# A field-pair interaction kernel: four pairs of fields transposed by VectorE and DMAs instead of TensorE

## The chip, the core and the metric

The kernel runs on one core of a Trainium2 chip. The core has five engines that run side by side: TensorE (PE, matmuls), VectorE (DVE), ScalarE (ACT), GpSimd (POOL) and SyncE (SP, which here only issues DMAs). The metric is the device time of one execution in microseconds (us), lower is better.

## What is computed

32 embedding tables of 64 columns, a batch of 512, and for each of the 496 pairs of fields a 64x64 matrix:

```python
e = jnp.stack([tbl_0[ids[:, 0]], ..., tbl_31[ids[:, 31]]], axis=1)     # (512, 32, 64)
row, col = np.triu_indices(32, k=1)
z = jnp.einsum('bni,oni,bno->bn', e[:, row], kernel, e[:, col])        # (512, 496)
h = jnp.concatenate([z, dense_ctx], axis=1)
h = jnp.maximum(h @ W_top1 + b_top1, 0.0)
h = jnp.maximum(h @ W_top2 + b_top2, 0.0)
y = h @ W_top3
```

## The kernel before

All matmuls want the embeddings transposed: 64 dimensions on the partitions, the batch of 512 in the free dimension. Two fields make a *pair* of 128 partitions, and `e_pair` holds the 16 pairs. Pairs 0 to 2 are looked up by one-hot matmuls. The 13 others (3 to 15) are gathered by POOL (L380), 104 indirect DMAs, eight per pair in the order of the pairs, each of 128 rows of 64 values. They land in `rows` with the batch on the partitions. `transpose` (L560) then has PE turn four blocks of 128x128 per pair into PSUM, and ACT copies the result into `e_pair` (L429) and counts `e_done`. For every second pair ACT also makes rearranged copies (`mix`, L431), and SP builds `e_quad` tiles out of two pairs by eight DMAs (`build_quad`, L339).

The work itself is a list of 124 *couples* (numbers 0 to 123). For a couple PE makes two matmuls against a block of `kernel_t` (L644), which the trace shows as four records; DVE multiplies the result in PSUM by `e_pair` or `e_quad` (L544), one operation of 128x1024. PE may be three couples ahead of DVE (`T_RING`). Groups of couples are then summed over partitions by PE (L599, eight records per group). Up to couple 67 a group has two couples and PE sums two groups at a time, behind every fourth couple. From couple 68 on ("quads") a group has four couples, POOL first adds its halves (L389, two additions per group, 26 in all), and PE sums one group behind every fourth couple, beginning behind couple 81. Four groups are left for a last burst. Three dense layers end the kernel.

Pair q is used from couple `FIRST_OF[q]` on: pair 10 from 46, 11 from 57, 12 from 68, 13 from 80, 14 from 92, 15 from 105. PE's order is written out by hand. `TRANSPOSE_AFTER` puts the transposes of a pair three couples ahead of the last moment: those of pairs 11, 12, 13, 14 and 15 stand behind couples 53, 64, 76, 88 and 101. In the trace, PE's runs of matmuls begin with couple 47 at 97.46 us, 51 at 102.95, 55 at 109.22, 63 at 120.20, 67 at 126.48; DVE's products of couples 47 to 50 begin at 98.64.

SP is one queue. It loads `kernel_t` in groups of eight couples, load g holding couples 8g to 8g + 7. Load g waits until PE has done couple 8(g - 2) - 1, since three groups fit into `k_sb`. Between the loads stand the quad builds, and behind load 10 the weights.

Of the kernel before, what the change touches and what calls it, by code (L numbers as in the profile page):

```python
# [8 lines left out]
F32, I32 = mybir.dt.float32, mybir.dt.int32  # L9
# [3 lines left out]
P = 128  # L13
BATCH, FIELDS, EMBED = 512, 32, 64
DENSE, HID1, HID2 = 16, 512, 256
NB = BATCH // P
PAIRS = FIELDS // 2
# [7 lines left out]
ONEHOT_AT = [0, 1, 2]  # L25
# [144 lines left out]

LEAD_FROM, LEAD = 8, 3
TRANSPOSE_AFTER = {-1: [0, 1, 2, 3]}
for _q in range(4, PAIRS):
    TRANSPOSE_AFTER.setdefault(FIRST_OF[_q] - 1 - (LEAD if _q >= LEAD_FROM else 0), []).append(_q)

# [28 lines left out]
    return [slot if slot >= PAIRS else 4 * (q // 4) + slot for _, slot, _ in MIXED_BANKS[m]]  # L206


def tower(nc, ids, ids_in_rows, id_spread, row_number, tables, kernel_t, consts, w1, dense_t, b1, w2, b2, w3, y):
    ctx = ExitStack()  # L210
    with ctx:
        def sb(name, shape, dt=F32):
# [5 lines left out]
        def sem(name):  # L218
            return ctx.enter_context(nc.semaphore(name))
# [32 lines left out]

        table_rest = [prod[0:TABLE_P, 1 + i, :] for i in range(len(ONEHOT_AT))]
        table_last = [prod[0:TABLE_P, 1 + len(ONEHOT_AT) + i, 0:BATCH].bitcast(BF16) for i in range(len(ONEHOT_AT))]

        def upper_half(numbers):
            return numbers.bitcast(BF16).rearrange("p (n two) -> p n two", two=2)[:, :, 1]
# [62 lines left out]
        def load_table(engine, j):  # L320
            rows_of = tables[ONEHOT_FIELDS[j]].rearrange("(p k) e -> p k e", p=TABLE_P)
            for part in TABLE_PARTS:
                engine.dma_start(table[part, j], rows_of[part]).then_inc(table_arrived[j], 16)

        def wait_for_addition(engine, d):
            engine.wait_ge(added, 2 * (d + 1))

        @block.sync
        def _(sp):
            sp.dma_start(idx[:], ids).then_inc(ids_arrived, 16)  # L330
            sp.dma_start(spread, id_spread).then_inc(spread_arrived, 16)
            sp.dma_start(row_numbers[:], row_number).then_inc(numbers_arrived, 16)

            sp.wait_ge(ids_arrived, 16)
            for j in range(2, ONEHOTS):
                load_table(sp, j)
                if j == 3:
                    sp.dma_start(const[:], consts).then_inc(const_arrived, 16)
            def build_quad(n):  # L339


                sp.wait_ge(e_done, max(2 * n + 2, ONEHOT_AT[-1] + 1))
                for i in range(4):
                    for h in range(2):
                        rows_in = slice(64 * (i % 2) + 32 * h, 64 * (i % 2) + 32 * h + 32)
                        sp.dma_start(e_quad[32 * i:32 * i + 32, 2 * n + h, :],
                                     e_pair[rows_in, 2 * n + i // 2, :]).then_inc(quad_built[n], 16)

            built = 0
            for g in range(K_GROUPS):  # L350
                while g >= K_RING and built < QUADS and FIRST_OF[2 * built + 1] <= K_GROUP * (g - K_RING + 1):
                    build_quad(built)
                    built += 1
                if g < K_EARLY:

# [36 lines left out]
        def _(act):  # L392
# [31 lines left out]
            def embed(q):  # L424
                if q in ONEHOT_AT:
                    act.wait_ge(onehot_used, ROW_CHUNKS * (ONEHOT_AT.index(q) + 1))
                else:
                    act.wait_ge(transposed, GATHERED_AT.index(q) + 1)
                nc.scalar.copy(e_pair[:, q, :], e_ps(q)).then_inc(e_done, 1)  # L429

            def mix(q):  # L431

                octet, second = divmod(q // 2, 2)
                act.wait_ge(e_done, q + 1)
                if second:
                    halves = (((upper, q - 1), (lower, q)), ((upper, q), (upper, q - 1)))
                else:
                    halves = (((upper, q), (lower, q - 1)), ((lower, q - 1), (lower, q)))
                for i, (above, below) in enumerate(halves):
                    slot = 2 * second + i  # L440
                    if octet:
                        act.wait_ge(prod_done, MEETS_MIXED[octet - 1][slot] + 1)
                    for to, (half_of, pair) in ((upper, above), (lower, below)):
                        nc.scalar.copy(e_pair[to, PAIRS + slot, :], e_pair[half_of, pair, :]).then_inc(mixed_done, 1)  # L444
# [30 lines left out]
        def _(dve):  # L475
# [44 lines left out]
            for k in range(NC):  # L520
                q, kind, n, h = COUPLES[k]
                g = GROUP_OF[k]
                within = k - GROUPS[g][0]
                if k == 0 or k == FIRST_OF[q]:
                    dve.wait_ge(e_done, q + 1)
                if kind == QUAD and n >= quads:
                    dve.wait_ge(quad_built[n], 8 * 16)
                    quads = n + 1
                if within == 0 and g >= P_RING // 2:
                    dve.wait_ge(summed, g - P_RING // 2 + 1)  # L530
                if within == 2 and QUAD_GROUPS.index(g) >= H_RING // 2:
                    wait_for_addition(dve, QUAD_GROUPS.index(g) - H_RING // 2)
                dve.wait_ge(t_done, k + 1)
                if kind == QUAD:
                    meets = e_quad[:, 2 * n + h:2 * n + h + 1, :].broadcast_to([P, 2, BATCH])
                elif kind == PAIR:
                    meets = e_pair[:, n:n + 1, :].broadcast_to([P, 2, BATCH])
# [21 lines left out]
        def _(pe):  # L559
# [70 lines left out]
            for k in range(-1, NC):  # L630
                if k >= 0:
                    q, kind, _, _ = COUPLES[k]
                    if k == 0 or k == FIRST_OF[q]:
                        pe.wait_ge(e_done, q + 1)
                    if k % K_GROUP == 0:
                        pe.wait_ge(k_arrived[k // K_GROUP], 16)
                    if k >= T_RING:
# [9 lines left out]
                for q in TRANSPOSE_AFTER.get(k, ()):  # L647
                    if q >= 2:

                        pe.wait_ge(e_done, q - 1 if q <= 4 else q)  # L650
                    if q in ONEHOT_AT:
                        look_up(q)
                    else:
                        transpose(q)
# [5 lines left out]

            pe.wait_ge(weights_arrived, 16 * (5 + STRIPS))

            pe.wait_ge(e_done, PAIRS)
# [99 lines left out]
```

## Time and profile before

| | us |
|---|---|
| median of 3 runs | 225.46 |
| lowest, highest | 224.68, 230.39 |
| the profiled execution | 224.72 |
| its span in the profile | 222.9 |

The profile is of one execution. Its span begins with the first instruction that is shown and ends with the last; the 1.8 us around it are in the time, not in the span. Times in the rows are us from the span's start, "L380" is line 380 of the kernel, "x16" counts merged records, and the bracket at the end says how long the engine was idle before and what ended it. Records of PE overlap, so the start of the next run of matmuls is a better mark than the end of one.

### The profile page before, as it was taken

The numbers are of one execution on the slowest core, as the hardware profiler recorded it, in microseconds if no ns is written. First come the engines' busy times: TensorE is split into PE (matmuls) and PEld (weight loads), VectorE is DVE, ScalarE is ACT, GpSimd is POOL, SyncE is SP. The second block draws the span as 40 slices with busy tenths as digits, with TensorE's granted clock in tenths as the row PEclk, the third lists the DMA queues.
The fourth block names the chain that finished last, engine by engine and source line by source line (L and its number), as shares of the span: only waits on it lengthen the run. The fifth ranks groups of instructions, "written<-read, shape, count | busy, mean of one in ns | idle before, by whom it ended". The sixth has DMA issues, their size and how long they took to land.

```text
span 222.9 us, 2945 instructions
## 1 busy us (share of the span) xinstructions
PE 216.0 (97%) x1157; PEld 79.3 (36%) x1157; DVE 163.0 (73%) x157; ACT 51.0 (23%) x76; POOL 161.0 (72%) x134
## 2 busy tenths in 40 slices
PE   7998999999889999999999999999999999999996
PEld 2353533333333333333333333233333333333441
DVE  3687487788875878788788789998999999910112
ACT  4987651510501060100500201301005100004210
POOL 4787777777777777777777779999999999900000
PEclk9999999999999999999999999999999999999999
DMA  5881144634253344223172923333030000000000
GB/s 159 200 289 28 24 111 121 164 91 124 53 107 108 84 124 96 89 37 113 28 212 35 372 59 106 92 96 97 0 96 14 36 0 0 0 3 0 0 0 0
DMA packets 10455, 18.76 MB, mean 84 GB/s; under 512 B 3774, under 2 KB 3908, under 8 KB 10313
## 3 DMA queue, kind: packets, MB, share of 16 engines
q1 hardware_dynamic: 6792, 14.64, 22.4%
q0 software_dynamic: 3328, 3.41, 7.9%
q10 hardware_dynamic: 320, 0.52, 0.8%
q8 instruction: 9, 0.15, 0.3%
q14 instruction: 6, 0.04, 0.1%
HBM read 14.89 MB, written 0.00 MB: 67 GB/s over the span
## 4 chain that ended last, share of the span: by engine, by line
POOL 59%; PE 24%; issue 14%; DMA 1%; DVE 1%; POOLq 0%
POOL rows L380 45%; POOL prod L389 14%; PE t_ps L644 10%; PE t_ps L659 5%; PE z_ps L599 4%; PE t_ps L681 3%; PE tr_ps L659 2%; DMA idx<-ids 1%; DVE half L544 1%; PE z_ps L689 0%; PE tr_ps L689 0%; PE tr_ps L566 0%; DVE rows L556 0%; POOLq L389 0%
## 5 line engine op out<-in xcount | busy, mean ns | idle before, releaser
L380 POOL DMA_INDIRECT rows<-table,idx x104 | 100.3, 965 | 33.8 <-issue 31.4
L644 PE MATMUL t_ps<-e_pair,k_sb 64*128 64x512 f32 x496 | 117.6, 607 | 0.9 <-ACT e_pair L429 0.7
L544 DVE TENSOR_TENSOR prod<-t_ps,e_pair 128x1024 f32<-128x1024 f32 x72 | 83.5, 1218 | 24.4 <-PE t_ps L644 24.3
L644 PEld LDWEIGHTS t_ps<-e_pair,k_sb 64*128 64x128 f32 x496 | 43.7, 186 | 71.3 <-issue 40.5
L389 POOL TENSOR_TENSOR prod<-prod,half 128x1024 f32<-128x1024 f32 x26 | 60.4, 2357 | 0.1
L599 PE MATMUL z_ps<-prod,const 128*32 128x512 f32 x392 | 48.1, 599 | 0.0
L429 ACT COPY e_pair<-tr_ps 128x512 f32<-128x512 f32 x14 | 8.2, 587 | 116.8 <-PE tr_ps L566 113.8
L544 DVE TENSOR_TENSOR half<-t_ps,e_quad 128x1024 f32<-128x1024 f32 x26 | 30.7, 1219 | 2.7 <-PE t_ps L644 1.4
L544 DVE TENSOR_TENSOR prod<-t_ps,e_quad 128x1024 f32<-128x1024 f32 x26 | 30.5, 1214 | 0.0
L599 PEld LDWEIGHTS z_ps<-prod,const 128*32 128x32 f32 x392 | 9.8, 109 | 29.8 <-issue 21.8
L444 ACT COPY e_pair<-e_pair 64x512 f32<-64x512 f32 x32 | 19.7, 617 | 0.8
L550 DVE TENSOR_SCALAR rows<-t_ps,b_sb 128x512 f32<-128x512 f32 x2 | 1.5, 750 | 15.4 <-PE t_ps L659 15.4
L484 DVE TENSOR_SCALAR e_quad<-prod,row_numbers 125x1024 bf16<-125x1024 f16 x19 | 9.2, 499 | 3.1 <-PE z_ps L585 1.4
L659 PE MATMUL t_ps<-z_sb,w_sb 128*128 128x512 f32 x24 | 10.9, 596 | 0.0
L585 PE MATMUL tr_ps<-e_quad,prod 125*64 125x512 bf16 x64 | 9.8, 379 | 0.0
L463 ACT COPY z_sb<-z_ps 28x512 f32<-28x512 f32 x4 | 2.3, 577 | 28.8 <-PE z_ps L599 28.8
L566 PE MATMUL tr_ps<-const,rows 128*128 128x128 f32 x48 | 7.9, 286 | 1.0 <-DMA rows<-table,idx 1.0
L566 PEld LDWEIGHTS tr_ps<-const,rows 128*128 128x128 f32 x48 | 5.0, 141 | 10.1 <-issue 10.1
L681 PE MATMUL t_ps<-rows,w_sb 128*128 128x512 f32 x16 | 7.0, 592 | 0.0
L585 PE MATMUL tr_ps<-e_quad,half 125*64 125x512 bf16 x32 | 6.3, 381 | 0.5 <-DVE e_quad L484 0.4
L659 PEld LDWEIGHTS t_ps<-z_sb,w_sb 128*128 128x128 f32 x24 | 4.5, 190 | 6.1 <-issue 6.1
L620 PE MATMUL tr_ps<-prod 128*128 128x512 bf16 x11 | 5.1, 628 | 1.5 <-DVE prod L494 1.5
(38 smaller groups left out, 65.4 us busy)
## 6 DMA issues: line engine op xcount, KB each, us to landing
k_sb<-kernel_t SPq DMA_DIRECT2D x15, 512.0 KB, 3.7
e_quad<-e_pair SPq DMA_DIRECT2D x56, 64.0 KB, 2.0
rows<-table,idx POOLq DMA_INDIRECT x104, 2.5
w_sb<-w SPq DMA_DIRECT2D x1, 1024.0 KB
half<-table SPq DMA_DIRECT2D x4, 224.0 KB
w_sb<-w SPq DMA_DIRECT2D x1, 512.0 KB
half<-table ACTq DMA_DIRECT2D x2, 224.0 KB
k_sb<-kernel_t SPq DMA_DIRECT2D x1, 256.0 KB, 2.7
```

What stands on the lines that cost most here:

```text
L380: nc.gpsimd.indirect_dma_start(out=rows[:, i // 2, t, EMBED * (i % 2):EMBED * (i % 2 + 1)], out_offset=None, in_=tables[f], in_offset=bass ...
L389: nc.gpsimd.tensor_tensor(to, to, of, ALU.add).then_inc(added, 1)
L429: nc.scalar.copy(e_pair[:, q, :], e_ps(q)).then_inc(e_done, 1)
L444: nc.scalar.copy(e_pair[to, PAIRS + slot, :], e_pair[half_of, pair, :]).then_inc(mixed_done, 1)
L484: nc.vector.tensor_scalar(onehot[:, n % OH_RING], ids_sb[:, 2 * i:2 * i + 2, :], row_numbers[:, k:k + 1], None, ALU.is_equal).then_inc(one ...
L544: nc.vector.tensor_tensor(ring[:, home(k)].rearrange("p (n b) -> p n b", n=2), t_ps[:, k % T_RING], meets, ALU.mult).then_inc(prod_done, 1)
L566: last = nc.tensor.transpose(e_ps(q)[:, P * t:P * t + P], rows[:, g, t, :], identity)
L585: last = nc.tensor.matmul(e_ps(q)[half], parts[part][:, side, k, :], onehot[:, n % OH_RING, side, :], start=(k == 0 and part == 0), stop=( ...
L599: last = nc.tensor.matmul(z_ps[32 * s:32 * s + 32, :], select, prod[:, slot, bank * BATCH:(bank + 1) * BATCH], start=(row == 0), stop=(g + ...
L644: last = nc.tensor.matmul(t_ps[:, k % T_RING, bank, :], k_sb[side, k % (K_RING * K_GROUP), :], e_pair[side, pair, :], start=True, stop=True)
L659: return nc.tensor.matmul(h1_ps[m], w1_sb[:, c, cols], z_sb[:, c, :], start=start, stop=stop)
L681: last = nc.tensor.matmul(h2_ps[m], w2_sb[:, c, m * P:(m + 1) * P], h1_sb[:, c, :], start=(c == 0), stop=(c == HID1 // P - 1))
```

## The change

Pairs 11 to 14 are no longer transposed by PE and copied by ACT. DVE transposes each gathered 128x512 tile in 32x32 blocks, ahead of couples 48, 55, 62 and 69, into the part of `rows` that pairs 3 to 6 have left. SP stores that tile to a scratch tensor in DRAM, waits for it, and loads it back with four DMAs that put each 32x32 block where it belongs in `e_pair`. The ids of these pairs are laid out in another order so that the blocks come out in batch order. `mix` of pairs 11 and 13 moves to the last moment before their first couple, since there is no transpose any more behind which it could stand.

```diff
+BY_VECTOR = [11, 12, 13, 14]
+BLOCKS_BEFORE = {11: 48, 12: 55, 13: 62, 14: 69, 15: 76}
+MOVED_AT = {11: 7, 12: 8, 13: 9, 14: 10, 15: 11}
+BLOCK = 32
...
+def embedded(q, all_of=range(PAIRS)):
+
+    return sum(p <= q and p not in BY_VECTOR for p in all_of)
...
-for _q in range(4, PAIRS):
+for _q in [q for q in range(4, PAIRS) if q not in BY_VECTOR]:
...
+MIXED_AFTER = {FIRST_OF[q] - 1: q for q in BY_VECTOR if q % 2}
...
+        blocks = [rows[:, u].rearrange("p t (c e) -> p (t c e)", c=P // BLOCK) for u in range(len(BY_VECTOR))]
...
+        def wait_for_embeddings(engine, q):
+            if q in BY_VECTOR:
+                engine.wait_ge(blocks_moved[BY_VECTOR.index(q)], P // BLOCK * 16)
+            else:
+                engine.wait_ge(e_done, embedded(q))
...
-                sp.wait_ge(e_done, max(2 * n + 2, ONEHOT_AT[-1] + 1))
+                if n == 0:
+                    wait_for_embeddings(sp, ONEHOT_AT[-1])
+                wait_for_embeddings(sp, 2 * n)
+                wait_for_embeddings(sp, 2 * n + 1)
...
+            def move_blocks(u):
+
+                sp.wait_ge(blocks_done, u + 1)
+                sp.dma_start(scratch[u], blocks[u]).then_inc(blocks_stored[u], 16)
+                sp.wait_ge(blocks_stored[u], 16)
+                stored = scratch[u].rearrange("(i e) (c b) -> c e i b", e=BLOCK, c=P // BLOCK)
+                for c in range(P // BLOCK):
+                    sp.dma_start(e_pair[BLOCK * c:BLOCK * c + BLOCK, BY_VECTOR[u], :].rearrange(
+                        "e (i b) -> e i b", i=P // BLOCK), stored[c]).then_inc(blocks_moved[u], 16)
...
+                for u, q in enumerate(BY_VECTOR):
+                    if g == MOVED_AT[q]:
+                        move_blocks(u)
...
+                if k in MIXED_AFTER:
+                    mix(MIXED_AFTER[k])
...
+                for u, p in enumerate(BY_VECTOR):
+                    if k == BLOCKS_BEFORE[p]:
+                        at = GATHERED_AT.index(p)
+                        dve.wait_ge(rows_arrived[at], 2 * 16 * NB)
+                        nc.vector.transpose(
+                            blocks[u].rearrange("p (c t b) -> p c t b", c=P // BLOCK, t=NB),
+                            rows[:, at].rearrange("p t (c e) -> p c t e", c=P // BLOCK)).then_inc(blocks_done, 1)
```

The same waits are replaced on DVE and PE at the first couple of a pair.

On PE, the rows around pair 11's transposes before (two MATMULs of L644 are one couple; the transposes stand behind couple 53, and `rows_arrived_8` is the gather of pair 11):

```order
L644 MATMUL t_ps<-e_pair,k_sb 128x512 [waits prod_done]
L644 MATMUL t_ps<-e_pair,k_sb 128x512
L566 MATMUL tr_ps<-const,rows 128x128 [waits rows_arrived_8,e_done]
L566 MATMUL tr_ps<-const,rows 128x128 x3
L644 MATMUL t_ps<-e_pair,k_sb 128x512 [waits prod_done]
L644 MATMUL t_ps<-e_pair,k_sb 128x512
L599 MATMUL z_ps<-prod,const 32x512 [waits prod_done]
L599 MATMUL z_ps<-prod,const 32x512 x3
```

and the same place now, on to couple 57, the first of pair 11:

```order
L698 MATMUL t_ps<-e_pair,k_sb 128x512 [waits prod_done]
L698 MATMUL t_ps<-e_pair,k_sb 128x512
L653 MATMUL z_ps<-prod,const 32x512 [waits prod_done]
L653 MATMUL z_ps<-prod,const 32x512 x3
L653 MATMUL z_ps<-prod,const 32x512 [waits prod_done]
L653 MATMUL z_ps<-prod,const 32x512 x3
L698 MATMUL t_ps<-e_pair,k_sb 128x512 [waits prod_done]
L698 MATMUL t_ps<-e_pair,k_sb 128x512
L698 MATMUL t_ps<-e_pair,k_sb 128x512 [waits prod_done,k_arrived_7]
L698 MATMUL t_ps<-e_pair,k_sb 128x512
L698 MATMUL t_ps<-e_pair,k_sb 128x512 [waits prod_done,blocks_moved_0]
L698 MATMUL t_ps<-e_pair,k_sb 128x512
```

The transposes are gone, and couple 57 waits for the four loads of pair 11 instead of ACT's copy.

On DVE, now, from the product of couple 54 to that of couple 61 (before, the rows were the same without the transposes and with `e_done` for `blocks_moved_0`):

```order
L598 TENSOR_TENSOR prod<-t_ps,e_pair 128x1024 [waits t_done,summed]
L575 STREAM_TRANSPOSE rows<-rows 128x512 [waits rows_arrived_9]
L598 TENSOR_TENSOR prod<-t_ps,e_pair 128x1024 [waits mixed_done,t_done]
L598 TENSOR_TENSOR prod<-t_ps,e_pair 128x1024 [waits t_done,summed]
L598 TENSOR_TENSOR prod<-t_ps,e_pair 128x1024 [waits t_done,blocks_moved_0]
L598 TENSOR_TENSOR prod<-t_ps,e_pair 128x1024 [waits t_done,summed]
L598 TENSOR_TENSOR prod<-t_ps,e_pair 128x1024 [waits t_done]
L598 TENSOR_TENSOR prod<-t_ps,e_pair 128x1024 [waits t_done,summed]
L598 TENSOR_TENSOR prod<-t_ps,e_pair 128x1024 [waits t_done]
```

Each transpose waits for the gather of its pair ahead of a product.

On SP, now, from the move of pair 12 (it stands behind load 8; pair 11's, of the same kind, behind load 7) to that of pair 14. Before, the same stretch held load 9, the build of quad 5 and load 10:

```order
L383 DMA scratch<-rows 128x512 [waits blocks_done]
L387 DMA e_pair<-scratch 32x4x128 [waits blocks_stored_1]
L387 DMA e_pair<-scratch 32x4x128 x3
L401 DMA k_sb<-kernel_t 128x1024 [waits t_done]
L383 DMA scratch<-rows 128x512 [waits blocks_done]
L387 DMA e_pair<-scratch 32x4x128 [waits blocks_stored_2]
L387 DMA e_pair<-scratch 32x4x128 x3
L377 DMA e_quad<-e_pair 32x512 [waits blocks_moved_0,e_done]
L377 DMA e_quad<-e_pair 32x512 x7
L401 DMA k_sb<-kernel_t 128x1024 [waits t_done]
L383 DMA scratch<-rows 128x512 [waits blocks_done]
L387 DMA e_pair<-scratch 32x4x128 [waits blocks_stored_3]
```

Each move is a store and four loads with two waits, and whatever stands behind it in SP's queue waits with it; the build of quad 5 now stands behind the move of pair 13.

## Rows read from the trace of the kernel before

**Rows 1.** Page, part 1: busy time and share of the span by engine.
```profile
PE 216.0 (97%) x1157; PEld 79.3 (36%) x1157; DVE 163.0 (73%) x157; ACT 51.0 (23%) x76; POOL 161.0 (72%) x134
```

**Rows 2.** Page, part 4: the chain that ended last, by engine and by line.
```profile
POOL 59%; PE 24%; issue 14%; DMA 1%; DVE 1%; POOLq 0%
POOL rows L380 45%; POOL prod L389 14%; PE t_ps L644 10%; PE t_ps L659 5%; PE z_ps L599 4%; PE t_ps L681 3%; PE tr_ps L659 2%; DMA idx<-ids 1%; DVE half L544 1%; PE z_ps L689 0%; PE tr_ps L689 0%; PE tr_ps L566 0%; DVE rows L556 0%; POOLq L389 0%
```

**Rows 3.** Timeline, PE, couples 47 to 55: start, duration, engine, line, operation.
```profile
97.46 3.70 PE L644 MATMUL t_ps<-e_pair,k_sb 64*128 64x512 f32 x16
...
102.95 2.85 PE L644 MATMUL t_ps<-e_pair,k_sb 64*128 64x512 f32 x12
...
105.72 0.66 PE L566 MATMUL tr_ps<-const,rows 128*128 128x128 f32 x4
...
109.22 3.70 PE L644 MATMUL t_ps<-e_pair,k_sb 64*128 64x512 f32 x16
```

**Rows 4.** Timeline, PE, the cycle of couples 63 to 66 and the next.
```profile
120.20 1.99 PE L644 MATMUL t_ps<-e_pair,k_sb 64*128 64x512 f32 x8
...
126.48 3.70 PE L644 MATMUL t_ps<-e_pair,k_sb 64*128 64x512 f32 x16
```

**Rows 5.** Timeline, DVE and PE, couples 71 to 90.
```profile
133.14 1.23 DVE L544 TENSOR_TENSOR half<-t_ps,e_quad 128x1024 f32<-128x1024 f32 x1 [0.87 <-PE t_ps L644]
...
137.74 0.66 PE L566 MATMUL tr_ps<-const,rows 128*128 128x128 f32 x4
...
151.80 0.66 PE L566 MATMUL tr_ps<-const,rows 128*128 128x128 f32 x4
...
152.54 2.35 DVE L544 TENSOR_TENSOR prod<-t_ps,e_quad 128x1024 f32<-128x1024 f32 x2
155.69 2.36 DVE L544 TENSOR_TENSOR half<-t_ps,e_quad 128x1024 f32<-128x1024 f32 x2 [0.80 <-POOL prod L389]
```

**Rows 6.** Timeline, DVE, products of couples 47 to 69.
```profile
98.64 4.62 DVE L544 TENSOR_TENSOR prod<-t_ps,e_pair 128x1024 f32<-128x1024 f32 x4 [0.87 <-PE t_ps L644]
...
104.12 4.66 DVE L544 TENSOR_TENSOR prod<-t_ps,e_pair 128x1024 f32<-128x1024 f32 x4 [0.87 <-PE t_ps L644]
...
110.40 4.62 DVE L544 TENSOR_TENSOR prod<-t_ps,e_pair 128x1024 f32<-128x1024 f32 x4 [1.62 <-PE t_ps L644]
...
128.79 2.34 DVE L544 TENSOR_TENSOR prod<-t_ps,e_quad 128x1024 f32<-128x1024 f32 x2
```

**Rows 7.** Groups by form, DVE on SBUF: count, busy us, mean ns, idle before.
```profile
L491 DVE TENSOR_TENSOR prod<-half 125x1024 f32<-125x1024 f32 x2 | 2.4, 1218 | 0.0
...
L491 DVE TENSOR_TENSOR prod<-half 125x512 f32<-125x512 f32 x2 | 1.4, 692 | 3.4 <-DMA half<-table 3.4
```

**Rows 8.** Timeline: POOL's gathers and additions, and PE where it meets them.
```profile
18.15 1.53 POOL L380 DMA_INDIRECT rows<-table,idx  x1 [0.31 <-issue]
...
63.74 0.94 POOL L380 DMA_INDIRECT rows<-table,idx  x1 [0.30 <-issue]
...
66.43 0.63 PE L566 MATMUL tr_ps<-const,rows 128*128 128x128 f32 x4 [0.95 <-DMA rows<-table,idx]
...
93.70 0.94 POOL L380 DMA_INDIRECT rows<-table,idx  x1 [0.30 <-issue]
...
134.71 60.43 POOL L389 TENSOR_TENSOR prod<-prod,half 128x1024 f32<-128x1024 f32 x26
...
143.40 1.07 PE L599 MATMUL z_ps<-prod,const 128*32 128x512 f32 x8
...
199.70 3.64 PE L599 MATMUL z_ps<-prod,const 128*32 128x512 f32 x32
```

**Rows 9.** Page, part 6 (DMA issues, KB each, us to landing); timeline of SP.
```profile
k_sb<-kernel_t SPq DMA_DIRECT2D x15, 512.0 KB, 3.7
e_quad<-e_pair SPq DMA_DIRECT2D x56, 64.0 KB, 2.0
...
110.77 4.97 SPq L346 DMA_DIRECT2D e_quad<-e_pair  x8
```

More of the change, by code:

```diff
@@ L206, in slots_met, with tower @@
     return [slot if slot >= PAIRS else 4 * (q // 4) + slot for _, slot, _ in MIXED_BANKS[m]]
-def tower(nc, ids, ids_in_rows, id_spread, row_number, tables, kernel_t, consts, w1, dense_t, b1, w2, b2, w3, y):
+def tower(nc, scratch, ids, ids_in_rows, id_spread, row_number, tables, kernel_t, consts, w1, dense_t, b1, w2, b2, w3, y):
     ctx = ExitStack()
@@ L305, in tower @@
         e_done = sem("e_done")
+        blocks_done = sem("blocks_done")
+        blocks_stored = [sem(f"blocks_stored_{u}") for u in range(len(BY_VECTOR))]
+        blocks_moved = [sem(f"blocks_moved_{u}") for u in range(len(BY_VECTOR))]
         mixed_done = sem("mixed_done")
@@ L427, in embed @@
                 else:
-                    act.wait_ge(transposed, GATHERED_AT.index(q) + 1)
+                    act.wait_ge(transposed, embedded(q, GATHERED_AT))
                 nc.scalar.copy(e_pair[:, q, :], e_ps(q)).then_inc(e_done, 1)
@@ L433, in mix @@
                 octet, second = divmod(q // 2, 2)
-                act.wait_ge(e_done, q + 1)
+                wait_for_embeddings(act, q - 1)
+                wait_for_embeddings(act, q)
                 if second:
@@ L523, in _ @@
                 within = k - GROUPS[g][0]
+                for u, p in enumerate(BY_VECTOR):
[5 more added lines that the diff above has]
+                            rows[:, at].rearrange("p t (c e) -> p c t e", c=P // BLOCK)).then_inc(blocks_done, 1)
                 if k == 0 or k == FIRST_OF[q]:
-                    dve.wait_ge(e_done, q + 1)
+                    wait_for_embeddings(dve, q)
                 if kind == QUAD and n >= quads:
@@ L633, in _ @@
                     if k == 0 or k == FIRST_OF[q]:
-                        pe.wait_ge(e_done, q + 1)
+                        wait_for_embeddings(pe, q)
                     if k % K_GROUP == 0:
@@ L648, in _ @@
                     if q >= 2:
-                        pe.wait_ge(e_done, q - 1 if q <= 4 else q)
+                        pe.wait_ge(e_done, q - 1 if q <= 4 else embedded(q - 1))
                     if q in ONEHOT_AT:
@@ L661, in _ @@
             pe.wait_ge(weights_arrived, 16 * (5 + STRIPS))
-            pe.wait_ge(e_done, PAIRS)
+            pe.wait_ge(e_done, embedded(PAIRS - 1))
             pe.wait_ge(z_done, CHUNKS - 1)
@@ L704 @@
     ids_in = np.asarray(inputs["ids"])
-    ids = ids_in[:, GATHERED_FIELDS].reshape(NB, P, 2 * GATHERED).transpose(1, 2, 0).reshape(P, 2 * GATHERED * NB)
+    in_turn = ids_in.reshape(NB, P, FIELDS).transpose(1, 2, 0)
+    in_quadrants = ids_in.reshape(P // BLOCK, NB, BLOCK, FIELDS).transpose(0, 2, 3, 1).reshape(P, FIELDS, NB)
+    ids = np.stack([(in_quadrants if FIELD_AT.index(f) // 2 in BY_VECTOR else in_turn)[:, f] for f in GATHERED_FIELDS],
+                   axis=1).reshape(P, 2 * GATHERED * NB)
     k_in = np.asarray(inputs["L0_rec_kernel"])
@@ L758 @@
     y = nc.dram_tensor("y", (1, BATCH), F32, kind="ExternalOutput").ap()
-    tower(nc, ap["ids"], ap["ids_in_rows"], ap["id_spread"], ap["row_number"], [ap[f"table_{f}"] for f in range(FIELDS)], ap["kernel_t"], ap["consts"], ap["w1"],
+    scratch = nc.dram_tensor("scratch", (len(BY_VECTOR), P, BATCH), F32, kind="Internal").ap()
+    tower(nc, scratch, ap["ids"], ap["ids_in_rows"], ap["id_spread"], ap["row_number"], [ap[f"table_{f}"] for f in range(FIELDS)], ap["kernel_t"], ap["consts"], ap["w1"],
           ap["dense_t"], ap["b1"], ap["w2"], ap["b2"], ap["w3"], y)
```

## The prediction

> **What bounds the kernel now.** I read the page first: PE is busy for 216.0 of 222.9 us [rows 1], so whatever takes time on PE is likely to be paid in full. The chain of work that ended last says something else: 59% of it is POOL, 45% the gathers of L380 and 14% the additions of L389 [rows 2]. Both can't be the bound at one time, so the timeline decides, stage by stage.
>
> In the stage that works on couples of pairs 9 to 11, PE repeats a cycle: four couples, then the sums of two groups. The cycle of couples 47 to 50 starts at 97.46 and the next at 102.95, 5.49 us later [rows 3]. DVE needs 4.62 us for its four products and is idle for 0.87 us before the next four [rows 6]: PE sets the pace, with DVE close behind.
>
> From couple 71 it turns round. DVE starts that product at 133.14, runs on without a gap until about 154.9 (the row at 152.54 lasts 2.35), and sits idle only at 155.69, for 0.80 us [rows 5]. Between 133.14 and 152.54 it makes 17 products, 1.14 us each. For this stretch DVE is the bound, at first because 11 couples follow without a sum on PE, later level with PE.
>
> POOL starts its 26 additions at 134.71, right behind the last gather, and never stops until 195.14: 60.43 / 26 = 2.32 us each [rows 8]. That date doesn't depend on PE at all. What depends on it are the sums of the quad groups. The first (behind couple 81) runs at 143.40 and needs two additions, done at 134.71 + 2 x 2.32 = 139.36; the last burst starts at 199.70, and the additions end at 195.14 [rows 8]. So POOL has about 4 us of slack. The chain passes through it by its way of following back; POOL would hold PE only if PE came 4 us earlier.
>
> **What is removed.** PE loses 16 transposes, four for each of pairs 11 to 14. Their price is read from cycles with and without them. Pair 11 stands behind couple 53 (row at 105.72): the cycle from 102.95 to 109.22 takes 6.27 us against 5.49, so 0.78 us [rows 3]. (The four matmuls are 0.66 us by themselves; breaking up the run of couples costs the rest.) Pair 12: 120.20 to 126.48, 6.28 us, 0.79 [rows 4]. Both lie where PE sets the pace, so both count in full: 1.57.
>
> Pair 13's transposes at 137.74 lie in the stretch where DVE runs without a gap [rows 5]. Without them PE waits for DVE instead: 0. Pair 14's at 151.80 are what makes DVE idle for 0.80 us at 155.69 [rows 5]. (The row names POOL, but the addition that this product needs is the sixth, done at 148.7; what else it waits for is PE's couple 90.) PE then sets the pace again, so this counts: 0.79. ACT loses four copies out of PSUM; nothing but these pairs waits for them: 0.
>
> Removed from the path: 0.78 + 0.79 + 0 + 0.79 = 2.36 us.
>
> **What DVE gains in work.** Four block transposes of 128x512 f32, ahead of couples 48, 55, 62 and 69. No row of the trace shows this operation. The nearest are 0.69 us for an operation on 125x512 f32 from SBUF and 1.22 us for twice the elements [rows 7]. I take 0.7, since size and memory are those of the first row. Each has to fit into the idle of its cycle. Ahead of couple 48 (99.8) and of 62 that is the 0.87 us behind the cycle's last product; ahead of couple 55 it is the gap of 1.62 before 110.40, which the missing transposes of pair 11 shorten to 0.84 [rows 6]. PE can be three couples ahead, so a product later by 0.7 us doesn't stop it: couple 53 starts about 1.5 us behind the end of product 50. Couple 69 follows the product of 68, whose row (128.79, two products) is followed by one more product and then the gap of 0.87 ahead of 133.14 [rows 5, 6]. Cost at 0.7: nothing four times. At 1.22: three times nothing lasting (the next cycle's gap takes it up), but the fourth stands ahead of the stretch in which DVE sets the pace, so 0.35. If that cover were gone, all four would cost 2.8.
>
> The Trainium skill (VectorE: DVE Perf Modes, "The three transpose paths") gives 311 ns for VectorE on a 128x128 bf16 block grid and 390 ns for TensorE; four times the former is an estimate of 1.24 us for this operation. By that the sum would be worse by 0.37 us; by the row of 0.69 us it is not. No row of the trace shows which holds for f32.
>
> DVE also waits for the gathered rows ahead of each transpose. A gather of pair 8 that starts at 63.74 is waited for by PE until 66.43, 2.7 us behind its start [rows 8]. The last of pair 11 starts at 93.70 [rows 8], so its rows are there at 96.4, and each pair comes 10 us later: 106.4, 116.4, 126.4. DVE asks at 99.8, 108.0, 118.6 and 128.4 (products of before, less what was saved by then). Margins 3.4, 1.6, 2.2, 2.0: no wait. Behind a late transpose would queue every later product, and PE behind them.
>
> **What SP gains.** Per pair one store of 256 KB to DRAM, a wait for it, and four loads of 64 KB. For pair 11: DVE is done at 100.5. The store has no row; 512 KB of k_sb land 3.7 us behind their issue, 64 KB of e_quad 2.0 [rows 9], so it lies between these and I take 3.2. Eight issues of e_quad take SP 4.97 us, 0.62 each [rows 9]: the fourth load starts 1.9 us behind the first and lands 2.0 to 3.7 later; its packets are a quarter as long as e_quad's, so I take 2.5. Together 7.6, there at 108.1. PE needs pair 11 at couple 57, third of the cycle that started at 109.22: 111.1 before, 110.3 with 0.78 saved. Margin 2.2 us; with both ends of the landings, 3.9 down to 0.5. Pairs 12 to 14 have over 8 us from their transpose to couples 68, 80 and 92: they start seven couples apart and are wanted eleven or twelve apart.
>
> Behind SP's waits queue the loads of k_sb and the building of quads. Load 8 waits for couple 48 and holds couples from 64, four cycles or 22 us later; the move holds it back by some 7 us, load 9 likewise. Quad 5 is now built behind the move of pair 13, which waits for DVE at couple 62 (119.3): issued from about 125 to 130, landed at 132; DVE wants it at couple 77, about 138.4. Load 10 follows at 130 and lands at 133.7, wanted at couple 80, near 140. The move of pair 14 (store behind load 10, landed near 135; loads issued by 137.5) and the nine DMAs of weights (9 x 0.62) put load 11 at 143, landed at 146.8, or about 148.5 if it has to queue behind 1.5 MB of weights at the rate of k_sb's rows (some 1.9 us per 512 KB beyond the first 2.0); couple 88 wants it at 149.3. That is the tightest place on SP: 1 to 2.5 us. The weights themselves are wanted in the last 30 us. All hidden, at 0. ACT's mixing of pair 11 now waits for the move, and its copies are met nine couples later: 0.
>
> **The sum.** The profiled execution took 224.72 us (span 222.9 and 1.8 around it): 224.72 - 2.36 + 0 = 222.36. The median of the runs shown is 0.74 above the profiled one, so by the median it is 223.1. I predict 222.8.
>
> **The rivals.**
> *A slow transpose on DVE (slower).* If it takes T, what sticks out is T less the gap: about 4 T - 3.5 us (four gaps of 0.84 to 0.87). It eats the gain of 2.36 from T = 1.46 on. The farthest row of this size is POOL's addition of 128x1024, 2.32 to 2.36 [rows 8]: with T = 2.36 the cost is 5.9, and the time 224.7 - 2.4 + 5.9 = 228.2. For it: the operation is in no row. Against it: DVE's other operations stay near the rows of [rows 7]. Chance 0.12.
>
> *The way through DRAM is late.* It begins to cost once transpose to landing takes over 9.8 us; each us more is one us lost at couple 57, paid once, since later pairs have more room. At 12.2 us nothing is left of the gain: 222.4 to 225.5. Load 11 of k_sb, late behind the same moves, costs in the same way. For it: margins of 2.2 and 1 to 2.5 us on transfers without a row. Chance 0.15.
>
> *POOL or its gathers become the bound.* With PE 1.57 us earlier, the first quad sum comes at 141.8 against 139.36, a slack of 2.5 us. Three transposes run while POOL gathers. One gather at 18.15 took 1.53 us where the steady one takes 0.94 [rows 8]; that happened while DVE was busy in SBUF. Were each transpose to hold a gather by 0.6 us, additions would start 1.8 us later: still inside the slack, but the rows of pair 13 would come 1.2 us later and leave 1.0. From 2.5 us on it takes the gain: 222.4 to 224.7. Chance 0.10. The Trainium skill (SBUF — State Buffer, "Who interferes with whom") says that GpSimd shares a port pair with VectorE and that some VectorE operations, an f32 copy in SBUF among them, lock it out of writing descriptors; whether the block transpose is one of these no run here shows yet.
>
> *All four pairs count.* If DVE's stretch has hidden room and pair 13 counts too: 221.6 to 222.3. Chance 0.08.
>
> *The forecast*, 222.4 to 223.1, gain 1.9 to 2.6: 0.55.
>
> **The chances.** A measurement of this kernel tells about 2% (4.5 us) from no change. Faster than 221.0 needs a gain nearly twice that of all rows together, so only what I have not seen: 0.06. Slower than 230.0 needs T near 2.8 or a trip of 17 us: 0.05. Same: 0.89. The range of 8 in 10 reaches from all four pairs counting to a trip or a transpose that eats the gain: 221.3 to 225.8.
>
> **What would show it.** PE's cycle with couples 51 to 54 takes 5.5 us, and so does that with 63 to 66. The DVE gap before couple 90 is under 0.1 us, that before couple 71 still there but shorter. The transpose's row says 0.6 to 0.8 us; no wait of PE for moved blocks. The additions still start near 134.7 and run without a gap. The prediction is wrong if PE waits at couple 57, if the transpose's row is above 1.4 us, or if the additions start 2 us later.

## The result, and the profile after

| | before, us | after, us |
|---|---|---|
| median of 18 runs each, side by side | 225.86 | 223.16 |
| span of the profiled execution | 222.9 | 220.3 |

The ratio of the two is 0.9881, with a 95% interval of 0.9854 to 0.9907: 1.2% faster, clear of noise and short of 2%. The medians are of all runs, while the ratios in this document leave out executions that took over 1.5% longer than the fastest of the same kernel. The page after, part 1 and the chain by engine and by line, against [rows 1, 2]:

```profile
PE 213.4 (97%) x1141; PEld 77.6 (35%) x1141; DVE 165.5 (75%) x161; ACT 48.6 (22%) x72; POOL 161.1 (73%) x134
...
PE 69%; POOL 21%; issue 7%; DMA 2%; DVE 0%
PE t_ps L698 41%; POOL rows L424 21%; PE z_ps L653 17%; PE t_ps L713 5%; PE t_ps L735 3%; PE tr_ps L713 2%; DMA rows<-table,idx 1%; PE tr_ps L620 1%; DMA idx<-ids 1%; PE z_ps L743 0%; PE tr_ps L743 0%; DVE rows L610 0%
```

PE has 16 instructions and 2.6 us fewer, DVE four instructions and 2.5 us more. The chain has moved from POOL's additions to PE, though POOL does what it did before; that is how little the 14% of L389 in [rows 2] said. Gathers go on at 0.94 us through a transpose of DVE (one starts at 99.97, the transpose lasts from 99.84 to 100.54), and the additions start where they did and never stop. POOL's timeline:

```profile
99.97 0.94 POOL L424 DMA_INDIRECT rows<-table,idx  x1 [0.30 <-issue]
...
134.75 60.44 POOL L433 TENSOR_TENSOR prod<-prod,half 128x1024 f32<-128x1024 f32 x26
```

PE's timeline, the places of [rows 3, 4, 5]: couples 47 to 55, 63 to 67, 71 to 81, and 86 to 90:

```profile
97.52 3.70 PE L698 MATMUL t_ps<-e_pair,k_sb 64*128 64x512 f32 x16
...
103.01 3.70 PE L698 MATMUL t_ps<-e_pair,k_sb 64*128 64x512 f32 x16
...
108.50 3.70 PE L698 MATMUL t_ps<-e_pair,k_sb 64*128 64x512 f32 x16
...
119.48 3.70 PE L698 MATMUL t_ps<-e_pair,k_sb 64*128 64x512 f32 x16
...
124.97 3.70 PE L698 MATMUL t_ps<-e_pair,k_sb 64*128 64x512 f32 x16
...
130.46 11.50 PE L698 MATMUL t_ps<-e_pair,k_sb 64*128 64x512 f32 x44
...
141.89 1.07 PE L653 MATMUL z_ps<-prod,const 128*32 128x512 f32 x8
...
147.51 3.70 PE L698 MATMUL t_ps<-e_pair,k_sb 64*128 64x512 f32 x16
...
152.14 3.70 PE L698 MATMUL t_ps<-e_pair,k_sb 64*128 64x512 f32 x16
```

The cycle of couples 51 to 54 takes 5.49 us (6.27 before), that of 63 to 66 also 5.49 (6.28), that of 86 to 89 takes 4.63 (before from 149.03 to 154.44, 5.41). The stretch from couple 71 to the first quad sum takes 11.43 us, as before (131.97 to 143.40), with no transpose in it now. So the gains stand at pairs 11, 12 and 14 and none at pair 13: 0.78 + 0.79 + 0.78 = 2.35.

DVE's timeline, the transpose ahead of couple 48 and the place where before it was idle for 0.80 us:

```profile
98.70 1.23 DVE L598 TENSOR_TENSOR prod<-t_ps,e_pair 128x1024 f32<-128x1024 f32 x1 [0.87 <-PE t_ps L698]
99.84 0.70 DVE L575 STREAM_TRANSPOSE rows<-rows 128x512 f32<-128x512 f32 x1
100.47 3.45 DVE L598 TENSOR_TENSOR prod<-t_ps,e_pair 128x1024 f32<-128x1024 f32 x3
...
104.19 4.62 DVE L598 TENSOR_TENSOR prod<-t_ps,e_pair 128x1024 f32<-128x1024 f32 x4 [0.27 <-PE t_ps L698]
...
151.03 2.34 DVE L598 TENSOR_TENSOR prod<-t_ps,e_quad 128x1024 f32<-128x1024 f32 x2
153.39 2.36 DVE L598 TENSOR_TENSOR half<-t_ps,e_quad 128x1024 f32<-128x1024 f32 x2
```

The transpose lasts 0.70 us and puts the next product back by 0.63. The gap behind it shrinks from 0.87 to 0.27, PE's cycle doesn't change. The Trainium skill (Vector Engine (DVE) Microarchitecture Reference, section 3.8) says that the transposing front end sustains one element per cycle and lane. At the 0.96 GHz that the Trainium skill states for the engine (VectorE: DVE Perf Modes, "Specifications"), an estimate for 512 columns is 533 ns; the trace's 0.63 us to the next instruction is within 0.1 us of it. No other size was run.

The way through DRAM for pair 11, timeline of SP and ACT, and the page's landings:

```profile
100.57 0.34 SPq L383 DMA_DIRECT2D scratch<-rows  x1
...
104.20 1.76 SPq L387 DMA_DIRECT2D e_pair<-scratch  x4
106.01 0.43 SPq L401 DMA_DIRECT2D k_sb<-kernel_t  x1
...
107.91 2.54 ACT L489 COPY e_pair<-e_pair 64x512 f32<-64x512 f32 x4 [17.03 <-DMA e_pair<-scratch]
...
scratch<-rows SPq DMA_DIRECT2D x4, 256.0 KB, 3.6
e_pair<-scratch SPq DMA_DIRECT2D x16, 64.0 KB, 2.1
```

The transpose ends at 100.54 and ACT can use the blocks at 107.91, 7.4 us later. PE starts couple 57, the third of the cycle at 108.50, at about 110.35: 2.4 us to spare.

**A yardstick for what follows.** The part ahead of couple 47 varies between executions (PE starts couple 47 at 97.4 to 102.1 us in the traces of this study), by its first lookups and by when the rows of pair 8 arrive. All kernels of the study are the same up to couple 38 at least, and their differences lie behind couple 47 (pair 10's excepted). So I measure from PE's start of couple 47 to the end of the span: before 97.46 to 222.9, 125.4 us; after 97.52 to 220.3, 122.8. Of these 2.66 us, 0.33 have nothing to do with the change: PE's run of couples 98 to 101 lasted 4.03 us in that one execution of before, and 3.70 in the one after; the thrice kernel below has such a run too. What is left is 2.33, the 2.35 of above.

### The profile page after: what moved, and what is told of

The parts are those of the page before. It is cut to its first block, busy times and chain, and to the rows that moved or that the text cites. A ratio compares the mean times of both kernels' runs of the same rounds, so it can differ in the third digit from the quotient of the medians.

```text
span 220.3 us, 2938 instructions
## 1 busy us (share of the span) xinstructions
PE 213.4 (97%) x1141; PEld 77.6 (35%) x1141; DVE 165.5 (75%) x161; ACT 48.6 (22%) x72; POOL 161.1 (73%) x134
## 4 chain that ended last, share of the span: by engine, by line
PE 69%; POOL 21%; issue 7%; DMA 2%; DVE 0%
PE t_ps L698 41%; POOL rows L424 21%; PE z_ps L653 17%; PE t_ps L713 5%; PE t_ps L735 3%; PE tr_ps L713 2%; DMA rows<-table,idx 1%; PE tr_ps L620 1%; DMA idx<-ids 1%; PE z_ps L743 0%; PE tr_ps L743 0%; DVE rows L610 0%
## 5 line engine op out<-in xcount | busy, mean ns | idle before, releaser
L473 ACT COPY e_pair<-tr_ps 128x512 f32<-128x512 f32 x10 | 5.9, 588 | 87.9 <-PE tr_ps L620 85.0
L538 DVE TENSOR_TENSOR prod<-half 125x512 f32<-125x512 f32 (+1 forms) x4 | 3.8, 954 | 3.5 <-DMA half<-table 3.5
L620 PE MATMUL tr_ps<-const,rows 128*128 128x128 f32 x32 | 5.2, 286 | 1.0 <-DMA rows<-table,idx 1.0
## 6 DMA issues: line engine op xcount, KB each, us to landing
half<-table SPq DMA_DIRECT2D x4, 224.0 KB
```

The costliest lines, as they stand in the source:

```text
L620: last = nc.tensor.transpose(e_ps(q)[:, P * t:P * t + P], rows[:, g, t, :], identity)
```

## The experiments

### Which pairs count

Only pair 13 moved; then all but pair 13:

```diff
-BY_VECTOR = [11, 12, 13, 14]
+BY_VECTOR = [13]
```
```diff
-BY_VECTOR = [11, 12, 13, 14]
+BY_VECTOR = [11, 12, 14]
```

> Only pair 13 goes by VectorE and DRAM; pairs 11, 12 and 14 are transposed by PE as before. Theory (only what stands where PE sets the pace counts): pair 13 lies where DVE runs without a gap, so PE's run of couples 71 to 81 still takes 11.43 us from its start to the sums behind it, and the span stays at that of the kernel before, 222.9 us (+-0.3), the ratio to before at 1.00. Rival (each pair removed from PE gives the same): the gain of 2.6 us of the span over four pairs is 0.65 each, so 222.25 us.

> Pairs 11, 12 and 14 go by VectorE and DRAM, pair 13 is transposed by PE. Theory: the whole gain is there without pair 13, span 220.3 us as with four pairs; PE's run of couples 71 to 81 takes 11.43 us with the transposes inside. Rival (each pair counts the same): 0.65 us more than the changed kernel, 220.95.

Only pair 13: ratio 1.003 (0.9996 to 1.0065); from couple 47 to the end 99.83 to 224.9, 125.1 us. Its span is 2.0 us above that of before and not equal to it, as I had expected; all of the difference comes from ahead of couple 47, where the lookups ended 3.4 us late, 2.4 of which were left by then. Behind it, 125.1 us are those of before without its stray 0.33; equal shares would have given 124.5. All but 13: ratio 0.992 (0.988 to 0.996), 97.91 to 220.6, 122.7 us. The PE timeline of the first and of the second:

```profile
134.33 11.50 PE L698 MATMUL t_ps<-e_pair,k_sb 64*128 64x512 f32 x44
145.77 1.07 PE L653 MATMUL z_ps<-prod,const 128*32 128x512 f32 x8
```
```profile
130.84 5.85 PE L698 MATMUL t_ps<-e_pair,k_sb 64*128 64x512 f32 x24
136.62 0.66 PE L620 MATMUL tr_ps<-const,rows 128*128 128x128 f32 x4
137.20 5.14 PE L698 MATMUL t_ps<-e_pair,k_sb 64*128 64x512 f32 x20
142.27 1.07 PE L653 MATMUL z_ps<-prod,const 128*32 128x512 f32 x8
```

11.44 us without the transposes and 11.43 with them inside. In a stretch where DVE sets the pace, work taken off PE is replaced by waiting. The rival of equal shares (0.65 each) falls. Pairs 11, 12 and 14 were not moved one by one; their shares are read from their cycles.

### What DVE's added work costs when it grows

Each transpose made twice, and three times; the extra ones write where nobody reads. For three, the range is `range(4, 6)`:

```diff
+                        for spare in range(4, 5):
+                            nc.vector.transpose(
+                                rows[:, spare].rearrange("p t (c b) -> p (t c b)", b=BLOCK).rearrange(
+                                    "p (c t b) -> p c t b", c=P // BLOCK, t=NB),
+                                rows[:, at].rearrange("p t (c e) -> p c t e", c=P // BLOCK))
                         nc.vector.transpose(
```

> The changed kernel with each of VectorE's transposes made twice (the first into a part of rows that nobody reads), 1.33 us in place of 0.70. Theory (the gaps of DVE hide them): what sticks out of the gap of 0.87 us is 0.46 us. Ahead of couples 48, 55 and 62 the next gap takes it up; ahead of couple 69 it pushes the stretch in which DVE sets the pace, so the span is 220.7 us. By the prediction's formula 4 T - 3.5 it would be 1.8 us more, 222.1. Rival (VectorE's added work is paid in full): 4 x 0.63 = 2.5 us more, 222.8.

> The changed kernel with each of VectorE's transposes made three times (two of them into parts of rows that nobody reads), about 1.96 us in place of 0.70. The prediction's formula 4 T - 3.5 gives 4.3 us, span 224.6, slower than before. Theory refined: PE may be three couples ahead, so of the 1.09 us that stick out of a gap only about half stops PE at couples 48, 55 and 62, and all of it at couple 69: 2.7 us, span 223.0. Rival (paid in full): 4 x 1.26 = 5.0 us more, 225.3.

Twice: ratio 0.993 (0.989 to 0.998), 97.43 to 220.8, 123.4 us, 0.6 above the changed kernel for 2.4 us more work (an added transpose takes 0.59 to 0.60 us of DVE, four of them). Thrice: ratio 1.005 (1.001 to 1.009), 98.61 to 224.7, 126.1 us, 3.3 above it, of which 0.33 are a stray run (156.26, 4.03 us); 3.0 (2.7 expected) for 4.7 us more work. PE's timeline of the thrice kernel:

```profile
104.10 4.40 PE L703 MATMUL t_ps<-e_pair,k_sb 64*128 64x512 f32 x16
...
110.28 2.85 PE L703 MATMUL t_ps<-e_pair,k_sb 64*128 64x512 f32 x12
...
113.68 1.13 PE L703 MATMUL t_ps<-e_pair,k_sb 64*128 64x512 f32 x4 [0.55 <-DVE prod L603]
...
133.75 12.32 PE L703 MATMUL t_ps<-e_pair,k_sb 64*128 64x512 f32 x44
146.01 1.07 PE L658 MATMUL z_ps<-prod,const 128*32 128x512 f32 x8
```

The cycle at 104.10 is 6.18 us long in place of 5.49, so 0.69 are lost, not the 0.94 that stick out of the gap (0.63 and twice 0.59, less 0.87); the next loses 0.82, the one with couple 62 0.70 (122.08 to 128.27), and the stretch from 133.75 to 146.01 loses 0.83. The gaps of DVE are what hides the transposes: the first 0.63 us of each are free, 0.59 more cost 0.15 on average, and again 0.59 more cost 0.6, all of itself. Two transposes exceed the gap of 0.87 by 0.35 us, and about 0.2 of it isn't paid. That fits PE's lead of three couples over DVE, which was not varied.

### How late the move may be

Pair 11's transpose further back, ahead of couple 50, 52 and 53 in turn, with nothing else changed:

```diff
-BLOCKS_BEFORE = {11: 48, 12: 55, 13: 62, 14: 69, 15: 76}
+BLOCKS_BEFORE = {11: 50, 12: 55, 13: 62, 14: 69, 15: 76}
```

> The changed kernel with pair 11's transpose ahead of couple 50 in place of 48, 2.3 us later. Theory (the way through DRAM has a margin): in the changed kernel ACT could use the moved blocks at 107.91, PE wants them at couple 57, at 110.35, so the margin is 2.4 us and a move later by 2.3 us costs nothing: from PE's start of couple 47 to the end of the span 122.8 us, as in the changed kernel. Rival (the margin is smaller, since PE waits for four landings and its own start): PE idles ahead of couple 57 and the stretch is longer by that idle.

> The changed kernel with pair 11's transpose ahead of couple 53, about 6.6 us later than ahead of 48 (the product of 52 ends at 106.5 in place of 99.8). Theory: the blocks are there at about 114.6, PE idles some 4.2 us ahead of couple 57 (margin 2.4), paid once: from couple 47 to the end 127.0 us, slower than before by 1 %. Rival (something else than the move decides when couple 57 starts, and later gaps take the delay up): no more than 1 us.

> Pair 11's transpose ahead of couple 52, one product (1.14 us) earlier than ahead of 53. With the transpose ahead of 53, PE idled 2.35 us at couple 57 and then ran at a granted clock of 0.50 for about 3 us, 4.26 us in all between the starts of couples 47 and 59 beyond the changed kernel. Theory (an idle of PE costs twice, since the clock falls behind it): an idle of about 1.2 us, and whether the clock falls behind so short an idle is what is asked; if it does not, couples 47 to 59 take 1.2 us longer than in the changed kernel (16.47 us there), from couple 47 to the end 124.0; if it does, about 1.6 us more, 125.6. Rival (the idle alone counts, clock unchanged in both): 1.2 here, and 2.4 with the transpose ahead of 53.

| ahead of couple | from couple 47 to the end, us | PE idle at couple 57 | ratio to before |
|---|---|---|---|
| 48 (changed kernel) | 97.52 to 220.3: 122.8 | 0 | 0.988 |
| 50 | 99.35 to 222.1: 122.8 | 0 | 0.988 (0.984 to 0.992) |
| 52 | 97.42 to 221.7: 124.3 | 1.23 | 0.994 (0.991 to 0.998) |
| 53 | 97.48 to 224.5: 127.0 | 2.35 | 1.007 (1.004 to 1.010) |

Ahead of 50 nothing was lost. I had expected a margin of 2.4 us of which 2.3 are used up; far less was. The transpose ended at 104.63 and ACT could use the blocks at 110.45, a trip of 5.8 us and not 7.4; PE started couple 57 at about 112.18, so 1.7 us were left:

```profile
110.45 2.54 ACT L489 COPY e_pair<-e_pair 64x512 f32<-64x512 f32 x4 [17.74 <-DMA e_pair<-scratch]
```

With 53 the total came out as expected, 127.0, but not by the way that I had expected. I had an idle of 4.2 us; it was 2.35, since the trip took 5.7 us (107.12 to 112.82). The rest is in the clock. PE's timeline of the kernel with 53, and its windows (length; busy time and records of PE, PEld, DVE, ACT, POOL; then PE's granted clock, DMA share, GB/s):

```profile
112.80 3.59 PE L698 MATMUL t_ps<-e_pair,k_sb 64*128 64x512 f32 x8 [2.35 <-DMA e_pair<-scratch]
116.32 1.96 PE L653 MATMUL z_ps<-prod,const 128*32 128x512 f32 x16
...
111.00:112.00 1.00, 0.00 (x0) 0.00 (x0) 1.00 (x2) 0.00 (x0) 0.83 (x1) 1.00 0.57 148
112.00:113.00 1.00, 0.20 (x2) 0.20 (x4) 0.22 (x1) 0.18 (x1) 0.70 (x2) 1.00 1.06 160
113.00:114.00 1.00, 1.00 (x4) 0.46 (x4) 0.00 (x0) 0.97 (x2) 0.69 (x2) 0.52 0.85 229
114.00:115.00 1.00, 1.00 (x4) 0.34 (x2) 0.20 (x1) 0.95 (x3) 0.70 (x2) 0.50 0.98 389
115.00:116.00 1.00, 1.00 (x4) 0.00 (x0) 1.00 (x1) 0.36 (x1) 0.86 (x1) 0.50 0.48 144
116.00:117.00 1.00, 1.00 (x10) 0.31 (x12) 0.52 (x2) 0.00 (x0) 0.83 (x1) 0.77 0.28 64
```

Behind the idle of 2.35 us the granted clock is 0.50, the lower of its two levels (1.2 GHz), for some 3 us, and couples 57 and 58 take 3.59 us where two couples take 1.99. Behind the idle of 1.23 us (kernel with 52) it stays at 1.00 and the two couples take their usual 1.99:

```profile
111.62 1.99 PE L698 MATMUL t_ps<-e_pair,k_sb 64*128 64x512 f32 x8 [1.23 <-DMA e_pair<-scratch]
...
112.00:113.00 1.00, 1.00 (x6) 0.39 (x4) 0.29 (x2) 0.95 (x3) 0.69 (x2) 1.00 0.89 289
113.00:114.00 1.00, 1.00 (x10) 0.17 (x10) 1.00 (x1) 0.97 (x2) 0.70 (x2) 1.00 0.97 371
```

An idle of 1.89 us stands in the trace of the kernel with 50, where PE waits for the rows of pair 8. The granted clock stays at 1.00 behind it too, and the sums that follow (from 68.88) take their usual 1.92 us:

```profile
68.32 0.63 PE L620 MATMUL tr_ps<-const,rows 128*128 128x128 f32 x4 [1.89 <-DMA rows<-table,idx]
...
69.00:70.00 1.00, 1.00 (x12) 0.29 (x13) 0.00 (x0) 0.57 (x1) 0.75 (x1) 1.00 0.22 39
```

### The idle and the clock apart

The kernel with 53, and PE makes three matmuls that nobody reads ahead of its wait:

```diff
                     q, kind, _, _ = COUPLES[k]
+                    if k == FIRST_OF[11]:
+                        for _ in range(3):
+                            nc.tensor.matmul(tr_ps[:].rearrange("p t b -> p (t b)"),
+                                             k_sb[upper, 56 % (K_RING * K_GROUP), :], e_pair[upper, 10, :],
+                                             start=True, stop=True)
                     if k == 0 or k == FIRST_OF[q]:
                         wait_for_embeddings(pe, q)
```

> Pair 11's transpose ahead of couple 53, and PE makes three matmuls whose result nobody reads (about 0.9 us each, into the free bank of the transposes) ahead of its wait at couple 57. Theory (of the 4.26 us that the late move cost, 2.4 are the idle and 1.7 the lower clock behind it): with the idle filled the granted clock stays at 1.00, couples 57 and 58 take 2.0 us in place of 3.6, and from couple 47 to the end it takes 125.5 us in place of 127.0, though PE does 2.7 us more work. Rival (couples 57 and 58 were slow because of the moved data or of DVE's late products): 127 us or more.

```profile
111.54 2.73 PE L689 MATMUL tr_ps<-e_pair,k_sb 64*128 64x512 f32 x6
114.01 1.98 PE L703 MATMUL t_ps<-e_pair,k_sb 64*128 64x512 f32 x8
...
114.00:115.00 1.00, 1.00 (x7) 0.52 (x8) 0.00 (x0) 0.95 (x2) 0.70 (x2) 1.00 0.90 184
115.00:116.00 1.00, 1.00 (x10) 0.24 (x10) 0.74 (x1) 0.95 (x3) 0.87 (x1) 1.00 0.88 346
```

From couple 47 to the end 98.74 to 224.0, 125.3 us against 127.0, ratio 1.0003 (0.996 to 1.005). PE did 2.5 us more work and this stretch was 1.7 us shorter. DVE's product of couple 55 was as late (12.4 us behind the start of couple 47 in both) and the blocks came at the same time (15.3 us behind it in both), so the rival falls: it was the clock. That stands on the two traces. In the times the two kernels, each beside the one before, have ratios of 1.007 (1.004 to 1.010) and 1.0003 (0.996 to 1.005), whose intervals just overlap.

### Further pairs

```diff
-BY_VECTOR = [11, 12, 13, 14]
-BLOCKS_BEFORE = {11: 48, 12: 55, 13: 62, 14: 69, 15: 76}
-MOVED_AT = {11: 7, 12: 8, 13: 9, 14: 10, 15: 11}
+BY_VECTOR = [10, 11, 12, 13, 14]
+BLOCKS_BEFORE = {10: 39, 11: 48, 12: 55, 13: 62, 14: 69, 15: 76}
+MOVED_AT = {10: 6, 11: 7, 12: 8, 13: 9, 14: 10, 15: 11}
```
```diff
-BY_VECTOR = [11, 12, 13, 14]
+BY_VECTOR = [11, 12, 13, 14, 15]
```

> The changed kernel with pair 10 moved too, transposed ahead of couple 39, moved behind load 6 of k_sb. Theory (where PE sets the pace 0.78 us per pair, if the way through DRAM keeps up): the rows of pair 10 land at 86.4, DVE asks at 86.3, the trip takes 7.4 us from the end of the transpose, so the blocks are there at 94.5, and PE without the transposes of pair 10 wants couple 46 at 94.0: a wait of about 0.5 us against a gain of 0.78, so 0.0 to 0.5 us better than the changed kernel. Rival (the trip fits as for the later pairs): 0.8 us better. Other rival (SP's queue is late for load 7 or quad 4): slower.

> The changed kernel with pair 15 moved too, transposed ahead of couple 76, moved behind load 11. Theory: PE gains 0.79 us at couple 101, but DVE's transpose stands in the stretch where DVE has no gap and costs 0.63 us there, so the sum is 0.1 to 0.2 us better, nothing to be measured. Rival (each pair counts on PE and is free on DVE): 0.8 us better. From couple 47 to the end of the span 122.6 against 122.8 us.

> Pairs 10 to 14 moved, the same kernel as before in the study, for a tighter interval. Theory: pair 10's transposes stood between a run of couples and its sums and cost 0.59 us there, so 0.6 us better than the changed kernel (0.3 %), ratio to before 0.985. Rival: no better than the changed kernel.

> The changed kernel once more beside the one with pair 10 moved, on the same chip. Both theories: ratio to before 0.988.

Pair 10, looked at from the start of couple 39: 85.96 to 220.3 in the changed kernel, 134.3 us; 86.52 to 220.3 with pair 10 moved, 133.8, and 87.65 to 221.4 in its second run, 133.75. So 0.6 us better in the trace. DVE waited 0.32 us for the rows, the store landed in 2.2 us, the four loads were issued by 91.90, 4.0 us behind the end of the transpose, and PE didn't wait. The wait of about 0.5 us that I had expected for PE didn't come, and the gain wasn't the rival's 0.8 either. In the times it doesn't show: the first run of this kernel has a ratio of 0.987 (0.982 to 0.992), the second 0.990 (0.984 to 0.995), beside 0.986 (0.983 to 0.990) for the changed kernel run with it. It can't be told from the changed kernel.

Pair 15: ratio 0.987 (0.985 to 0.989), 102.07 to 224.8, 122.7 us: no gain to be measured, as expected, where the rival had 0.8 us. PE gains 0.59 and not the 0.79 that I had put in, since the transposes of pair 15, like those of pair 10, stand between a run and its sums (the cycle from 161.40 to 166.62 in the changed kernel takes 5.22 us, without them 4.63). DVE's transpose costs 0.60 of its 0.63 us: the stretch from couple 71 to the first quad sum takes 12.03 us (135.00 to 147.03) in place of 11.43, which shows from the other side that DVE sets the pace there. The transpose stops PE, whose row reads

```profile
143.71 3.39 PE L698 MATMUL t_ps<-e_pair,k_sb 64*128 64x512 f32 x12 [0.60 <-DVE prod L598]
```

This trace also shows the clock fall at another place, ahead of couple 47 and so outside the numbers above. The rows of pair 8 came late, PE was idle for 3.12 us, and behind it the granted clock was 0.50, as at couple 57 above. Timeline and windows:

```profile
69.62 1.09 PE L620 MATMUL tr_ps<-const,rows 128*128 128x128 f32 x4 [3.12 <-DMA rows<-table,idx]
...
70.00:72.00 2.00, 2.00 (x12) 0.71 (x14) 0.00 (x0) 0.59 (x1) 1.39 (x3) 0.50 0.07 16
72.00:74.00 2.00, 2.00 (x16) 0.51 (x10) 0.00 (x0) 0.00 (x0) 1.50 (x2) 0.84 0.14 33
```

## Why the prediction was right, and where it was not

**What bounds.** Reading the timeline against the chain was right: POOL kept its dates to 0.04 us, and the 2.33 us were had in spite of "POOL 59%".

**What is removed.** 0.78, 0.79, 0 and 0.79 were forecast; the cycles show 0.78, 0.79, 0 and 0.78, and the runs with and without pair 13 show the 0. The predicted 222.8 us stand against a median of 223.16, in a series whose median of before was 0.4 above the one that I had; that is inside the range of 221.3 to 225.8 and 0.06 above the narrow band of 222.4 to 223.1. The ratio's interval allows gains from 2.1 to 3.3 us, so the times alone don't confirm 2.36; the cycles do. The price of 0.78 doesn't hold for every pair, though: it is for transposes that break up a run of couples. Pair 10's stand between a run and its sums, and moving them gave 0.6 (in the changed kernel that cycle takes 85.96 to 92.04, 6.08 us, against 5.49); the same holds for pair 15's (0.59).

**What DVE gains.** 0.7 us was taken from the row of [rows 7] and is what came. That was partly luck: the row is of another operation, and no run shows that the two cost the same at other sizes. The estimate of 1.24 us from four times the Trainium skill's 311 ns (VectorE: DVE Perf Modes, "The three transpose paths") was far off for f32 in one instruction; the measurement decides. The chance that VectorE's transpose would hold POOL's gathers did not come true: they took 0.94 to 0.95 us through all four, so no run here shows this operation holding a gather up. One date was off: the forecast had DVE ask for pair 12's rows at 108.0, but PE's saving comes only behind the product of couple 54, and the transpose started at 108.72, as late as that product ended before. The rows were there, so it cost nothing.

**What SP gains.** The trip was put at 7.6 us and took 7.4 in this trace: the store a little longer (3.6 against 3.2), the four issues a little shorter (1.76 us in all against 2.5). That it came so close is in part luck, since the same move took as little as 5.8 us in other traces (below). Load 11, the tightest place, was issued at 140.17 and not at 143:

```profile
140.17 0.35 SPq L401 DMA_DIRECT2D k_sb<-kernel_t  x1
```

**What was mis-sized.** Two rivals had wrong prices. "About 4 T - 3.5 us" for a slow transpose gives 4.0 us for the 1.88 us that three transposes took, and 3.0 were measured; it left out that PE may be three couples ahead, which by the account above absorbs a part of what sticks out. Between the twice and the thrice kernel (0.6 and 3.0 us) the gain of 2.33 would be eaten near T = 1.7 us, not at 1.46. And for a late move, "each us more is one us lost" holds only for a short idle: 1.23 us of idle cost 1.5, 2.35 us cost 4.2. Both terms stood at zero in the sum, so the forecast didn't suffer. My expectation for the kernel with the transpose ahead of 53 came out in total only because two errors cancelled: a trip of 7.4 us that took 5.7, and a slow clock that I had not counted.

**Still open.** What the stray 0.33 us of a run of couples are, seen in two of the executions. And the trip through DRAM of pair 11 took from 5.7 to 7.4 us for the same bytes. Where it stands doesn't decide it: ahead of couple 48 it took 7.4 and 7.3 us in the two traces of the changed kernel, 6.2 and 5.8 in those with pair 10 moved, 6.8 without pair 13 and 6.5 with pair 15. Most of the difference is in the store, which landed after 3.6 us in the first two and after 2.2 and 2.1 in the next two. What makes it so was not tried, so a margin smaller than this spread of 1.7 us isn't safe.

## What to carry to other kernels

Price a removed instruction by the cycle with it against the cycle without it, not by its own duration, and count it only where its engine sets the pace at that moment: of four equal removals three paid and one gave nothing. Work that is moved to the second engine is free up to the gap it leaves per cycle, and beyond it costs in full but for a little (0.2 us here, which fits the first engine's lead). A transfer with a wait in the middle is fine as long as it stays early. Once TensorE has to wait for it, a short wait (1.23 us here) is paid about once and a longer one (2.35 us here) nearly twice, by itself and by the slow clock behind it.

## What the runs showed of the hardware

TensorE's granted clock went from 1.00 to 0.50 right behind an idle of 2.35 us and of 3.12 us, and stayed at 1.00 behind ones of 1.23 and 1.89 us. At 0.50, two couples took 3.59 us in place of 1.99. In that kernel (transpose ahead of 53) the 1.7 us that this cost were won back by filling the idle with matmuls of no use. VectorE's 32x32 block transpose of 128x512 f32 took 0.70 us, 0.63 to the next instruction, and POOL's gathers kept their 0.94 us beside it. A 256 KB store to DRAM landed after 2.4 to 4.3 us in the changed kernel (median 3.6), and after 2.2 us (median) in the kernel with pair 10. A quiet queue doesn't explain the quicker ones: the store of pair 11 took 3.6 us in the changed kernel though SP had issued nothing for 13 us before it (87.13 to 100.57).
